# Wider one-hots with padded rows, transposes emptied by one engine, and pair reads split over two queues in a DLRM tower

**Profiler page.** The page is one execution under the profiler, slowest core; times in us unless marked ns, Lnnn a source line. Parts: engine busy times, 40 slices in busy tenths (PEclk is TensorE's granted clock), DMA queues, the critical chain, the costliest instruction groups (busy, mean ns, idle before and its releaser), DMA issues.

```text
span 396.1 us, 10137 instructions
## 1 busy us (share of the span) xinstructions
PE 334.3 (84%) x4266; PEld 325.4 (82%) x4266; DVE 216.0 (55%) x375; ACT 109.7 (28%) x215; POOL 279.2 (70%) x263
## 2 busy tenths in 40 slices
PE   3386669997999959999999989998999799987556
PEld 2386558996999959999999879997999799986556
DVE  2789649834576335745576336834574348633212
ACT  4541532222313212123313321223212331141211
POOL 5888778777787777777787778777877778772000
PEclk9599889999999989999999989999999999999858
DMA  8974353442244232442344233332343233312120
GB/s 219 259 179 124 109 179 103 91 120 66 81 106 118 64 96 73 91 123 56 97 106 128 57 90 90 81 122 81 86 91 122 55 91 95 68 52 64 38 35 1
DMA packets 42052, 38.65 MB, mean 98 GB/s; under 512 B 31189, under 2 KB 33365, under 8 KB 42007
## 3 DMA queue, kind: packets, MB, share of 16 engines
q1 hardware_dynamic: 32361, 20.88, 19.4%
q0 software_dynamic: 8192, 16.79, 16.7%
q10 hardware_dynamic: 1453, 0.34, 0.4%
HBM read 32.39 MB, written 5.59 MB: 96 GB/s over the span
## 4 chain that ended last, share of the span: by engine, by line
POOL 70%; issue 20%; PE 5%; DMA 2%; ACTq 2%; DVE 0%; POOLq 0%; ACT 0%
POOL arrived L369 70%; PE ps L451 3%; ACTq L281 1%; PE ps L444 1%; DMA ids_all<-in_ids_dram 1%; DMA arrived<-in_tbl_dram,ids_all 1%; DMA z_scratch<-prod 1%; PE ps_tr L429 1%; PE ps L506 1%; ACTq L273 0%; POOLq L117 0%; DVE prod L245 0%; DVE h L673 0%; DVE pairs_t L586 0%; ACT pairs_t L705 0%
## 5 line engine op out<-in xcount | busy, mean ns | idle before, releaser
L369 POOL DMA_INDIRECT arrived<-in_tbl_dram,ids_all x256 | 278.4, 1087 | 79.8 <-issue 77.7
L411 PE MATMUL ps<-onehot,table 125*128 125x256 f32 x1280 | 158.4, 286 | 12.9 <-DVE table L579 8.8
L411 PEld LDWEIGHTS ps<-onehot,table 125*128 125x128 f32 x1280 | 156.4, 194 | 13.9 <-DVE table L579 13.5
L568 DVE TENSOR_SCALAR onehot<-ids_wide,vocab_f 125x768 fp32r<-125x768 f16 (+1 forms) x192 | 129.6, 675 | 27.7 <-PE ps L411 12.8
L238 DVE COPY cols<-ps_tr 128x384 f32<-128x384 f32 (+1 forms) x40 | 24.5, 613 | 66.4 <-PE ps_tr L429 66.2
L444 PE MATMUL ps<-cols 128*52 128x52 f32 x2048 | 55.1, 214 | 5.7 <-issue 4.4
L444 PEld LDWEIGHTS ps<-cols 128*52 128x52 f32 x2048 | 52.4, 129 | 8.8 <-issue 5.9
L429 PE MATMUL ps_tr<-ident,arrived 128*128 128x128 f32 x272 | 40.9, 288 | 21.4 <-DMA arrived<-in_tbl_dram,ids_all 17.0
L429 PEld LDWEIGHTS ps_tr<-ident,arrived 128*128 128x128 f32 x272 | 32.4, 147 | 23.6 <-DMA arrived<-in_tbl_dram,ids_all 17.9
L451 PE MATMUL ps<-pairs_t,w 120*128 120x256 f32 (+1 forms) x288 | 42.1, 296 | 9.4 <-DVE pairs_t L586 9.4
L695 ACT COPY cols<-ps 128x1024 f32<-128x1024 f32 (+3 forms) x32 | 23.7, 768 | 92.9 <-PE ps L411 92.9
(11 more groups left out here) (44 smaller groups left out, 94.5 us busy)
## 6 DMA issues: line engine op xcount, KB each, us to landing
z_scratch<-prod SPq DMA_DIRECT2D x62, 84.5 KB
ids_wide<-ids_scratch SPq DMA_DIRECT2D x7, 640.0 KB
arrived<-in_tbl_dram,ids_all POOLq DMA_INDIRECT x256
raw_a<-in_tbl_dram SPq DMA_DIRECT2D x4, 448.0 KB
arrived<-in_r_dense_features_dram SPq DMA_DIRECT2D x16, 64.0 KB, 2.6
raw_b<-in_tbl_dram SPq DMA_DIRECT2D x2, 448.0 KB
raw_d<-in_tbl_dram SPq DMA_DIRECT2D x2, 448.0 KB
arrived<-in_tbl_dram SPq DMA_DIRECT2D x2, 448.0 KB
```

The lines of the kernel that those rows point to most:

```text
L369: pool.indirect_dma_start(arrived[:, T % RING, a, :], None, tables[f], bass.IndirectOffsetOnAxis(ids_all[:, T, f:f + 1], 0)).then_inc(s_ro ...
L411: last = nc.tensor.matmul(group_half(k, x), table[0:VP, FIRST_OF[k] + x, part, q * D:(q + 1) * D], onehot[0:VP, e % OH, x, :], start=(q == ...
L568: nc.vector.tensor_scalar(onehot[0:VP, e % OH, 0:count, :], ids_wide[0:VP, FIRST_OF[k]:FIRST_OF[k] + count, :], vocab_f[0:VP, q:q + 1], No ...
```

**Timings so far.**

- median of 3 runs: 398.42 us (398.05 to 399.69)
- profiled execution: 397.92 us, span 396.1 us, mean granted clock 0.95
- PE (TensorE) busy: 334.3 us, 84%
- DVE (VectorE) busy: 216.0 us, 55%
- ACT (ScalarE) busy: 109.7 us, 28%
- POOL (GpSimd) busy: 279.2 us, 70%; idle between gathers 79.8 us
- chain that ended last: POOL 70%, issue 20%, PE 5%
- gathers (L369): 256, mean 1087 ns
- one-hots (L568): 192, 129.6 us, mean 675 ns
- PE waiting for gathered rows: 17.0 us in 7 waits
- picks of phases 1, 2, 3, 4, 6, 7 start at: 63.96, 107.33, 154.38, 195.55, 283.01, 326.39 us
- last product matmul of phase 7 ends at: 370.60 us

**Reference program.**

```python
e = jnp.stack([tbl_0[ids[:, 0]], ..., tbl_25[ids[:, 25]]], axis=1)   # 2048 x 26 x 128
combined = jnp.concatenate([dense[:, None, :], e], axis=1)           # 2048 x 27 x 128
inter = jnp.einsum('bfd,bgd->bfg', combined, combined)
z = jnp.concatenate([dense, inter[:, triu_i, triu_j]], axis=1)       # 128 + 351
h = jnp.concatenate([z, dense], axis=1)                              # 607
h = jnp.maximum(h @ W_top1 + b_top1, 0.0)                            # 512
h = jnp.maximum(h @ W_top2 + b_top2, 0.0)                            # 256
y = h @ W_top3                                                       # 1
```

**Patch.**

- The ten resident tables are picked in two groups of five instead of groups of 4, 3 and 3. A one-hot is written for five tables at once, into rows of 258 elements of which 256 are used; the ring still has four entries. VectorE's wait for its own previous one-hot is gone. A group has three PSUM banks.
- ScalarE alone empties all transposes; before, the batches alternated between VectorE and ScalarE.
- The raw tables of the start have ten buffers, six of them in space that `cols` and the one-hots use later, and none over the gathers' ring; GpSimd and the dense load no longer wait for the first eight splits.
- The third chunk of the pairs is read back on ScalarE's DMA queue in every phase; before, only in the last.
- The order of VectorE's and ScalarE's work in a phase changes: the pairs' low parts are made between the last one-hots, the next phase's one-hots are spread differently, and the fourth part of the first layer follows the first tile's fifth transpose.

```diff
-PICKED = [[(9, 4, 4)], [(1, 7, 3)], [(2, 9, 2), (23, 1, 1)]]
+PICKED = [[(1, 7, 3), (2, 9, 2)], [(9, 4, 4), (23, 1, 1)]]
...
+ROW = NS + 2
...
-RAWS = 8
+RAWS = 10
...
+GROUP_BANKS = 3
...
+        with nc.sbuf_tensor("raw_c", [P, RAWS - 4, VQ * D], F32) as raw_c:
+            pass
...
-        onehot = sb("onehot", [P, OH, WIDE, NS], F32R)
+        onehot = sb("onehot", [P, OH, WIDE, ROW], F32R)
...
-            j = raw_of(i)
-            if j < 6:
-                return (raw_a, raw_b, raw_d)[j // 2][:, j % 2, :]
-
-            return arrived[:, RING - 1, VQ * (j - 6):VQ * (j - 5), :].rearrange("p a d -> p (a d)")
+            return raw_a[:, j] if j < 2 else raw_d[:, j - 2] if j < 4 else raw_c[:, j - 4]
...
-        def empty_batch(engine, copy, me, T, b):
+        def empty_batch(engine, copy, T, b):
...
-            copy(dst, src).then_inc(s_cols[me], 1)
+            copy(dst, src).then_inc(s_cols, 1)
...
-            return ps[:, 2 * k + x // 2, NS * (x % 2):NS * (x % 2) + NS]
+            return ps[:, GROUP_BANKS * k + x // 2, NS * (x % 2):NS * (x % 2) + NS]
...
-                if n + 1 < PHASES:
-                    for chunk in range(3):
-                        read_pairs(sp, n, chunk)
-                else:
-                    read_pairs(sp, n, 0)
-                    read_pairs(sp, n, 1)
+
+                read_pairs(sp, n, 0)
+                read_pairs(sp, n, 1)
...
-                if T == RING - 1:
-                    pool.wait_ge(s_lo, RAWS)
...
-                if n == 0:
-                    pe.wait_ge(s_lo, FIRST_OF[k] + len(IN_GROUP[k]))
-                elif k == 0:
+                if n > 0 and k == 0:
...
+                        if n == 0 and q == 0:
+                            pe.wait_ge(s_lo, FIRST_OF[k] + x + 1)
...
-                                                    onehot[0:VP, e % OH, x, :],
+                                                    onehot[0:VP, e % OH, x, 0:NS],
...
-                    e = V if i % 2 else S
-                    pe.wait_ge(s_cols[e], batches_done(e, i))
+                    pe.wait_ge(s_cols, i - 1)
...
-                pick(n, 2)
...
-                    first_layer(n - 1, range(2, 4))
+                    first_layer(n - 1, range(2, 3))
                 turn(T0, 4)
+                if n > 0:
+                    first_layer(n - 1, range(3, 4))
...
-                    if e > 0:
-                        dve.wait_ge(s_onehot, e)
-                    nc.vector.tensor_scalar(onehot[0:VP, e % OH, 0:count, :],
+                    nc.vector.tensor_scalar(onehot[0:VP, e % OH, 0:count, 0:NS],
                                             ids_wide[0:VP, FIRST_OF[k]:FIRST_OF[k] + count, :],
                                             vocab_f[0:VP, q:q + 1], None, ALU.is_equal).then_inc(s_onehot, 1)
...
-                one_hot(n, 1, range(VQ))
...
+                one_hot(n, 1, range(n == 0, 6))
+                if n > 0:
+                    low_pairs(n - 1, range(2))
+                one_hot(n, 1, range(6, VQ))
...
-                empty_batch(dve, copy, V, T0, 1)
-                if n > 0:
-                    low_pairs(n - 1)
-                empty_batch(dve, copy, V, T0, 3)
-                if n > 0:
-                    for m in range(M1):
-                        low_h1(n - 1, m)
-                empty_products(dve, copy, V, T0, 1)
+                else:
+                    low_pairs(n - 1, range(2, 3))
                 if n + 1 < PHASES:
                     one_hot(n + 1, 0, range(0, 1))
-                empty_products(dve, copy, V, T0, 3)
-                empty_batch(dve, copy, V, T1, 0)
+                if n > 0:
+                    low_h1(n - 1, 0)
+                    low_h1(n - 1, 1)
                 if n + 1 < PHASES:
                     one_hot(n + 1, 0, range(1, 2))
...
                 if n > 0:
                     high_pairs(n - 1)
-                empty_picks(n, 2)
-                empty_batch(act, copy, S, T0, 0)
-                empty_batch(act, copy, S, T0, 2)
+                empty_picks(n, 1)
+                empty_batch(act, copy, T0, 0)
+                empty_batch(act, copy, T0, 1)
                 if n > 0:
                     high_h1(n - 1, 0)
                     high_h1(n - 1, 1)
-                empty_batch(act, copy, S, T0, 4)
+                empty_batch(act, copy, T0, 2)
+                empty_batch(act, copy, T0, 3)
+                empty_batch(act, copy, T0, 4)
...
-            read_pairs(act, PHASES - 1, 2)
+                read_pairs(act, n, 2)
```

More of the change, by code:

```diff
@@ L76, in users_before @@
     return [j for j in range(i) if raw_of(j) == raw_of(i)]
-def batches_done(e, count):
-    return count // 2 if e == V else (count + 1) // 2
+GROUP_BANKS = 3
 FIRST_LAYER_BANK, H2_BANK, Y_BANK, PRODUCT_BANK = 0, 0, 1, 2
@@ L139, in dlrm_tower @@
         h1 = sb("h1", [P, 2, M1, NS], F32R)
+        w1 = sb("w1", [P, 2, 4, M1, P], F32R)
+        w2 = sb("w2", [P, 2, M1, M2, P], F32R)
         with nc.sbuf_tensor("ids_t", [P, 2, P], F16) as ids_t:
             pass
[L142 to L145, removed]
+        with nc.sbuf_tensor("pairs_f", [P, 3, NS], F32) as pairs_f:
             pass
         prod = sb("prod", [P, 2, COLS, GT], F32)
-        pairs_f = sb("pairs_f", [P, 3, NS], F32)
         with nc.sbuf_tensor("raw_a", [P, 2, VQ * D], F32) as raw_a:
+            pass
+        with nc.sbuf_tensor("ahead", [P, 2, NS], F32), nc.sbuf_tensor("h2", [P, M2, NS], F32) as h2:
             pass
@@ L187, in dlrm_tower @@
         s_tr = sem("s_tr")
-        s_cols = [sem("s_cols_v"), sem("s_cols_s")]
+        s_cols = sem("s_cols")
         s_prod_ps = sem("s_prod_ps")
@@ L210, in raw @@
             j = raw_of(i)
-            if j < 6:
-                return (raw_a, raw_b, raw_d)[j // 2][:, j % 2, :]
-            return arrived[:, RING - 1, VQ * (j - 6):VQ * (j - 5), :].rearrange("p a d -> p (a d)")
+            return raw_a[:, j] if j < 2 else raw_d[:, j - 2] if j < 4 else raw_c[:, j - 4]
         def raw_loads(i):
-            return sum(2 if j in (NX, NX + 1) or j < NX else 1 for j in users_before(i) + [i]) + (i == NX + 1)
+            return sum(3 if j == NX + 1 else 2 if j <= NX else 1 for j in users_before(i) + [i])
         def pieces(i):
@@ L243, in empty_products @@
                 engine.wait_ge(s_z, 64 * T)
+            else:
+                engine.wait_ge(s_ids_d, 32)
+            if T > 0 and T % TP == 0:
+                engine.wait_ge(s_pairs_lo, 3 * (T // TP))
             src = products(q)[0:64 + M].rearrange("r g (c p) -> r p c g", p=2)
@@ L295, in load_dense @@
             def load_dense(T):
-                if T == RING - 1:
-                    sp.wait_ge(s_lo, RAWS)
                 if T >= RING:
@@ L401, in pick @@
                         pe.wait_ge(s_y, n - 1)
-                else:
-                    for q in (2 * k - 2, 2 * k - 1):
+                if n > 0:
+                    for q in ((0,), (1, 2, 3))[k]:
                         pe.wait_ge(s_prod[q % 2 == 0], quarters_done(TP * n - 1, q))
@@ L434, in multiply @@
                 if q == 0:
-                    for e in (V, S):
-                        pe.wait_ge(s_cols[e], batches_done(e, NB * (T + 1)))
+                    pe.wait_ge(s_cols, NB * (T + 1))
                     if T % TP == 0:
@@ L580, in split_piece, with low_pairs @@
                 last.then_inc(s_lo, 1)
-            def low_pairs(n):
-                for k in range(3):
+            def low_pairs(n, ks):
+                for k in ks:
                     rows = slice(0, CHUNK_ROWS[k])
@@ L620, in _ @@
             split_piece(3)
+            split_piece(4)
             for n in range(PHASES):
@@ L624, in _ @@
                 if n == 0:
-                    split_piece(4)
                     split_piece(5)
                     split_piece(6)
-                one_hot(n, 1, range(VQ))
-                if n == 0:
+                    one_hot(0, 1, range(0, 1))
                     split_piece(7)
@@ L632, in _ @@
                     split_piece(9)
-                one_hot(n, 2, range(VQ))
+                one_hot(n, 1, range(n == 0, 6))
+                if n > 0:
+                    low_pairs(n - 1, range(2))
+                one_hot(n, 1, range(6, VQ))
                 if n == 0:
@@ L636, in _ @@
                     split_piece(11)
-                empty_batch(dve, copy, V, T0, 1)
-                if n > 0:
-                    low_pairs(n - 1)
-                empty_batch(dve, copy, V, T0, 3)
-                if n > 0:
-                    for m in range(M1):
-                        low_h1(n - 1, m)
-                empty_products(dve, copy, V, T0, 1)
+                else:
+                    low_pairs(n - 1, range(2, 3))
                 if n + 1 < PHASES:
                     one_hot(n + 1, 0, range(0, 1))
-                empty_products(dve, copy, V, T0, 3)
-                empty_batch(dve, copy, V, T1, 0)
+                if n > 0:
+                    low_h1(n - 1, 0)
```

(33 more changed lines are left out.)

**Forecast.** TensorE's 41.2 us of work and GpSimd's slowed gathers, over 43 us, were taken to bound the steady phases together. Start 66.5 + seven phases 287 + tail 25.5 + outside the span 2 = 381 us, 374 to 391 in 8 of 10 cases.

**Effect.** New time over old: 0.9623, so faster.

The change makes the kernel faster: 384.19 us (median of 4, 381.94 to 385.33) against 399.06 us for the kernel before in the same comparison; the ratio is 0.9623, 95% interval 0.9566 to 0.9679. The prediction was 381 us. The profiled execution is the fastest of the four (381.94 us); no trace shows where the 2.2 us up to the median go.

A forecast was written before the change was run, and what follows sets the result against it.

The forecast's parts named there:

- The main cause: Steady phases: gathers slowed beside one-hots need over 43 us a phase; unslowed they keep ahead of TensorE and its waits vanish.
- That padded rows take the one-hot down to one element a cycle: VectorE's one-hots: padded rows drop them to the two-input subtraction's rate, 1280 elements in 1.4 to 1.5 us.
- That the one-element mode leaves GpSimd alone: GpSimd's gathers beside the padded one-hots: no longer slowed, unhindered 32 x 1.25 = 40 us a phase.
- The stall of the picks on VectorE: TensorE's picks: an entry is eaten in 1.22 us, VectorE falls behind, and TensorE stalls about 1.2 us a phase.
- VectorE's own work: VectorE during the picks: with four entries ready, twelve one-hots and two pair subtractions need about 18.5 us.
- The rest of the phase: TensorE's path: the 0.76 us wait for the pairs and the 0.63 us before the products go, leaving 39.8 us.
- Start and tail: Outside the seven phases: phase 1 starts near 66.5 us; the tail after 370.60 stays 25.5 us.
- the cost of the port: GpSimd's gathers in the kernel before: slowed by the one-hots they need over 43 us a phase, unhindered 40 us.

**Why the prediction was right, and which of its steps were off.**

- **The main cause.** The kernel became faster because GpSimd's gathers are no longer slowed by VectorE's one-hots. Before, a gather mostly took 1.12 to 1.15 us beside one-hots of three tables, up to 1.6 us beside those of four, and 0.94 us alone; GpSimd held 70% of the chain of work that ended last, and TensorE waited 17.0 us for rows. After, gathers take 0.94 us beside the one-hots and the waits are 1.3 us. With the padding of the one-hot rows undone and nothing else, the kernel took 428.3 us instead of 384.2; with 13 of 256 gathers left out of the kernel before it fell from 399.7 to 381.7 us; with as many left out of the kernel after nothing was gained (386.7 us). That is the mechanism that was forecast.

- **Where the 16 us are.** The seven phases before lasted 306.6 us, 18.4 more than seven undisturbed ones of 41.17. The waits for rows inside them are 17.0 - 2.2 (the one in phase 0) = 14.8 us. Of the other 3.6 us, 3.3 lie in the phases that start at 107.33 and 195.55 us. There the granted clock fell to the lower of its two levels behind the wait (0.50, which is 1.2 GHz, from 230 to 233 us; 0.96 on the mean of each of the two phases), and nine matmuls of the second layer take 2.27 us right after the wait and 1.31 a few us later. The other four phases with a wait (1.26 to 2.90 us) kept a granted clock of 1.00. After, no wait for rows is left in the seven phases, and they last 288.5 us.

```profile
229.71 1.61 PE L429 MATMUL ps_tr<-ident,arrived 128*128 128x128 f32 x7 [2.13 <-DMA arrived<-in_tbl_dram,ids_all]
230.96 2.27 PE L451 MATMUL ps<-h,w 128*128 128x256 f32 x9
...
234.90 1.31 PE L451 MATMUL ps<-h,w 128*128 128x256 f32 x9
```

- **That padded rows take the one-hot down to one element a cycle.** Right in mode, slightly short in size: 1.4 to 1.5 us were expected; it takes 1537 ns, and each starts 1455 ns after the one before. The Trainium skill says on the page "VectorE: DVE Perf Modes", section "Mode 2×_2P — use both read ports for one tensor", that the mode which makes two elements a cycle through both ports wants an even outermost dimension, or an odd one that is equal in source and destination. The runs agree: padded rows of five tables (1537 ns for 1280 elements) and of three (1013 for 768) are slow, padded rows of four are as fast as unpadded ones (755 and 754 ns for 1024), and unpadded rows of five take 888 ns. So the groups of five matter beside the padding: the padded destination has an odd number of rows, while the source is one unbroken run.

- **That the one-element mode leaves GpSimd alone.** Right: a gather takes 0.94 us beside padded one-hots of 1.54 us, and 2.09 us beside unpadded ones of 0.89 us. The page "SBUF — State Buffer" of the Trainium skill, section "Who interferes with whom", says the same in general: a VectorE instruction with one input in SBUF does not contend with GpSimd outside the two-port modes, and in one of them it holds the port pair which the two engines share. It adds that whichever starts first blocks the other for its whole length. In these traces nearly all of the delay falls on the gathers: of 128 unpadded one-hots of five tables three took over 0.93 us (the longest 1.09, the median 0.887), and of 128 one-hots of three tables in the kernel before seven took 0.86 us where the median is 0.62. The 128 padded ones of five tables took 1.53 to 1.55 us.

- **The stall of the picks on VectorE.** Forecast as 1.2 us a phase, measured as 1.8 (21.06 against 19.29 us). VectorE's own work, twelve one-hots and two subtractions, was sized well: 18.2 us (151.15 to 169.35) in the phase whose picks start at 149.66 us, against 18.5 forecast.

```profile
151.15 14.63 DVE L560 TENSOR_SCALAR onehot<-ids_wide,vocab_f 125x1280 fp32r<-125x1280 f16 x10 [0.18 <-PE ps L407]
165.69 0.75 DVE L578 TENSOR_TENSOR pairs_t<-pairs_f,pairs_t 120x256 fp32r<-120x256 f32 x2
166.36 2.99 DVE L560 TENSOR_SCALAR onehot<-ids_wide,vocab_f 125x1280 fp32r<-125x1280 f16 x2
```

What was sized too small is what surrounds that work. VectorE starts 1.5 us into the picks, when the first entry is free, and TensorE goes on 1.4 us after VectorE's last: 2.9 us, where the forecast leaves 19.3 + 1.2 - 18.5 = 2.0. The rest of the phase became 1.7 us shorter, where 1.4 were forecast, from two waits of TensorE that vanish (0.76 us for the pairs, 0.63 before the products). The two errors nearly cancel, which is luck: 41.0 us forecast, 41.2 measured. With unpadded one-hots in the same code a phase takes TensorE 39.5 us without its wait for rows, so the seven phases still pay some 12 us to VectorE's pace.

- **Start and tail.** Phase 1 was forecast at 66.5 us and starts at 67.27; the tail was forecast unchanged at 25.5 us and is 24.2. The start is the least steady part: with the third chunk of the pairs read on SyncE's queue phase 1 started at 69.7 us, and with 13 gathers left out at 71.5 us. In both, ScalarE waited 7 us to empty the last products until earlier stores had landed (3.2 us in the kernel after), and TensorE's picks waited for ScalarE. Why these stores land late was not tried.

- **What the change did not need.** With the third chunk of the pairs put back on SyncE's queue the kernel took 386.4 us, ratio 0.968 to the kernel before (0.9625 to 0.9735, against 0.9566 to 0.9679 with the whole change): no measurable difference. The price of ScalarE emptying all transposes was not measured by itself.

- **A step that failed behind the prediction.** The prediction took the cost of the port from what gathers took on the mean, over 43 us a phase against 40. On that the time with unpadded one-hots of five tables was expected at 390 to 396 us. It was 428.3. The slowdown isn't in proportion to VectorE's busy time (111.9 us of one-hots there, 129.6 us in the kernel before); it goes by the rhythm. One gather gets through for two one-hots, so gathers start 1.45 us apart where one-hots follow each other in 0.74 us (thirteen in 9.59 us in the kernel before), and 2.40 us apart where they follow in 1.20 us.

**What to carry to other kernels.**

When GpSimd issues gathers on the critical path, look at a gather beside and apart from VectorE's fast single-source instructions: if it is longer beside them, price the faster VectorE mode against what it takes from GpSimd, and by how far apart the VectorE instructions start rather than by busy shares. Here a destination with padded rows, odd in number, took an SBUF-to-SBUF `tensor_scalar` with an unbroken source from 888 to 1537 ns for 1280 elements without other changes; with an even number of rows nothing changed (754 and 755 ns for 1024). Such a trade pays only while the slower VectorE costs the engine it feeds less than the gathers cost it before. With groups of five that was 1.7 us a phase. With padding alone in the kernel before, where the groups of three are the ones that slow down, it was 4.5 us a phase, and the kernel became 4.5% slower.

**What the runs showed of the hardware that was not expected.**

- A gather of 0.94 us that meets a row of unpadded, fast one-hots gets through once in two of them, even with 0.31 us of idle VectorE time in between: 2.09 us beside one-hots of 0.89 us that start every 1.20 us.
- Padded one-hots of three tables, which wait for the semaphore of the one in front, took 1013 ns and started every 1.11 us, so 0.1 us behind the end of the one in front. Those of five tables, without that wait, took 1537 ns and started every 1.455 us, 80 ns before it. The wait was not tried by itself, so that it makes the difference is not shown.
